# Router map shared between DVE and ACT, fewer descriptor writes on POOL during the router, and a reordered last feed-forward stage

### What is the reference?

```python
x = x + _L0_gnn_ref(_layernorm(x), edge_index, ...)   # segment sum over edges, then 4 dense layers 256-512-1024-512-256
x = x + _L0_ffn_ref(_layernorm(x)[None], router_w, w1, w2, w3)[0]
x = x + _L1_gnn_ref(_layernorm(x), ...)               # attention over edges, 4 heads of 64
x = x + _L1_ffn_ref(_layernorm(x)[None], ...)[0]      # dense 256-1024-256 with gelu, for the top half by a router logit

def _L0_ffn_ref(x, router_w, w1, w2, w3):             # 8 experts, 2 per node
    logits = flat @ router_w.T
    probs = jax.nn.softmax(logits, axis=-1)
    topk_probs, topk_idx = jax.lax.top_k(probs, 2)
    topk_probs = topk_probs / (sum(topk_probs) + 1e-09)
    h = jax.nn.silu(h1) * h3                          # h1, h3 = flat by w1[e], w3[e], 682 wide
    out = sum over the two experts of gate * (h by w2[e])
```

### What does the change do?

In the router, the one-hot matrix `ohr` of rounds 1, 3 and 4 is made by ACT (ten Square activations and a Relu of one minus that) in place of a DVE comparison. The logits lie in two PSUM banks (15 and 10 blocks), and the best two are found in two parts. Six weight pieces in place of twelve are split beside the logits, and the other six between the end of the map and the first expert tile. The node numbers are computed ahead of the logits; the tile-to-expert list behind the map rounds. Buffers of the map lie where the raw weights of expert 7 go, whose load as a whole now waits for the end of the map. Of the edge records, 264 are written during the dense layers and 16 in the router. In the last stage `norm` of a later group moves into the gelu stretch, the exponential comes ahead of the copies, and DVE interleaves evacuations with the pieces of `fold`, which is cut in three.

```diff
-        EDGES_EARLY = 248
-        EDGES_ROUTER = 32
+        EDGES_EARLY = 264
+        EDGES_ROUTER = 16
...
         def load_expert(sp, e):
+            if e == X - 1:
+                sp.wait_ge(s_where, 1)
...
-        M = at("M", 31 * KB, [PB, NB * K2, X])
+        M = at("M", 189 * KB, [PB, NB * K2, X])
...
+            NF = 15
+            psL = [psHT[1][0:PB, 0:NF * X].rearrange("p (b e) -> p b e", e=X),
+                   psY[0:PB, 0:(NB - NF) * X].rearrange("p (b e) -> p b e", e=X)]
...
+            BY_ACT = (1, 3, 4)
...  scalar, router
-                        if b >= NB - SOON:
-                            half_w(b - (NB - SOON))
+                        if b >= NB - PIECES:
+                            half_w(b - (NB - PIECES))
...
+                for q, n in enumerate(BY_ACT):
+                    for j in range(JC):
+                        nc.scalar.activation(apart[:, j, :], iota[0:PB, :], ACT.Square, scale=-1.0,
+                                             bias=place3f[:, 0, JC * n + j:JC * n + j + 1]).then_inc(s_apart, 1)
+                    act.wait_ge(s_apart, JC * (q + 1))
+                    if n >= 2:
+                        act.wait_ge(s_map, n - 1)
+                    nc.scalar.activation(ohr[:, n % 2, :, :], apart[:, :, :], ACT.Relu, scale=-1.0,
+                                         bias=ones3[0:PB, 0:1]).then_inc(s_ohra, 1)
...
                 act.wait_ge(s_where, 1)
+                for n in range(PIECES, SOON):
+                    half_w(n)
                 halves_x(0, 0)
...  vector, router
-                for n in range(SOON):
-                    half_w(n)
-                dve.wait_ge(s_xn2st, 160)
-                dve.wait_ge(s_lg, NB)
+                dve.wait_ge(s_k3, 1)
...              (the node numbers)
+                for n in range(PIECES):
+                    half_w(n)
+                best_two(0)
+                best_two(1)
...
-                    nc.vector.tensor_tensor(ohr[:, n % 2, :, :], ..., ALU.is_equal).then_inc(s_valr, 1)
+                    if n not in BY_ACT:
+                        nc.vector.tensor_tensor(ohr[:, n % 2, :, :], ..., ALU.is_equal).then_inc(s_ohr, 1)
...
+                for n in range(PIECES, SOON):
+                    half_w(n)
                 halves_x(0, 0)
...  scalar, last stage
-                        if c == 0 and m == 3:
-                            norm(1)
+                        if c < 4 and m == 3:
+                            norm(c + 1)
+                    if c < 3:
+                        lifted(c + 2)
                     if c < 4:
                         high_x(3 * c + 3)
                         high_x(3 * c + 4)
                     if c < 3:
-                        lifted(c + 2)
-                        spread(c + 2)
+                        twice(c)
                     if c < 4:
                         high_x(3 * c + 5)
                     if c < 3:
-                        norm(c + 2)
-                    if c < 5:
+                        spread(c + 2)
+                    if c in (3, 4):
                         twice(c)
...  vector, last stage
+                    if c < 3:
+                        unit(c + 2)
+                        low_x(3 * c + 3)
+                        lower(b0)
+                        fold(c + 2)
+                        low_x(3 * c + 4)
+                        lower(b0 + 1)
+                        stats6(c + 2)
+                        lower(b0 + 2)
+                        low_x(3 * c + 5)
+                        scales6(c + 2)
+                        lower(b0 + 3)
+                        continue
```

More of the change, by code:

```diff
@@ L238, in program @@
         s_halves = sem("s_halves")
-        s_tick = [sem("s_tick_act"), sem("s_tick_dve"), sem("s_tick_pe"), sem("s_tick_sp")]
+        s_tick = [sem("s_tick_act"), sem("s_tick_dve"), sem("s_tick_pe")]
         GRP = [(q, min(4, NB - q)) for q in range(0, NB, 4)]
@@ L564, in program @@
         s_raw = [sem(f"s_raw{e}") for e in range(X)]
-        s_last = sem("s_last")
         s_ex = sem("s_ex")
@@ L573, in load_expert @@
             for j in range(2):
-                if e == X - 1 and j == 1:
-                    sp.wait_ge(s_ex, 1)
                 sp.dma_start(raw[:, e * PIECES + 4 + j, :].rearrange("p (k c) -> p k c", c=D),
                              a["L0_ffn_w2"][e].rearrange("(k p) c -> p k c", p=128)[:, 3 * j:3 * j + 3, :]).then_inc(
-                                 s_raw[e] if e < X - 1 or j == 0 else s_last, 16)
+                                 s_raw[e], 16)
         ZIN = [accT, z1, z2, z1]
@@ L883, in program @@
         ones3 = at("ones3", 56 * KB + 512, [128, PB])
-        M = at("M", 31 * KB, [PB, NB * K2, X])
-        T = at("T", 31 * KB + 1600, [PB, NB * K2, X])
-        top = at("top", 31 * KB + 3200, [PB, NB, X])
-        topi = at("topi", 31 * KB + 4000, [PB, NB, X], U32)
+        M = at("M", 189 * KB, [PB, NB * K2, X])
+        T = at("T", 189 * KB + 1600, [PB, NB * K2, X])
+        top = at("top", 189 * KB + 3200, [PB, NB, X])
+        topi = at("topi", 189 * KB + 4000, [PB, NB, X], U32)
+        vals = at("vals", 189 * KB + 4800, [PB, NB * K2, 3], F16)
+        node = at("node", 189 * KB + 5120, [PB, 3, NB])
+        apart = at("apart", 31 * KB, [PB, 10, 128], F16)
         JC = 10
@@ L891, in program @@
         valt = at("valt", 42 * KB + 2240, [PB, 2, JC, 3, T2], F16)
-        vals = at("vals", 52 * KB, [PB, NB * K2, 3], F16)
-        node = at("node", 52 * KB + 320, [PB, 3, NB])
         place3 = at("place3", 52 * KB + 640, [PB, 2, NB * K2], I32)
@@ L944, in program @@
         s_valr = sem("s_valr")
+        s_place = sem("s_place")
+        s_apart = sem("s_apart")
+        s_ohr = sem("s_ohr")
+        s_ohra = sem("s_ohra")
         s_map = sem("s_map")
@@ L998, in _ @@
                                                 base=0, pattern=[[1, PB]], channel_multiplier=-1))
-                pool.sem_inc(s_k3, 1)
-                nc.gpsimd.iota(person[:, :], pattern=[[0, 1]], base=0, channel_multiplier=1,
-                               allow_small_or_imprecise_dtypes=True)
+                ch.step(nc.gpsimd.iota(person[:, :], pattern=[[0, 1]], base=0, channel_multiplier=1,
+                                       allow_small_or_imprecise_dtypes=True))
                 ch.step(nc.gpsimd.iota(spare[:, :], pattern=[[0, 1]], base=N + 1, channel_multiplier=1,
                                        allow_small_or_imprecise_dtypes=True))
+                pool.sem_inc(s_k3, 1)
                 nd = xn2_d.rearrange("(b p) d -> p b d", p=PB)
@@ L1053, in half_w @@
                 def half_w(n):
-                    act.wait_ge(s_raw[n // PIECES], 64 if n < (X - 1) * PIECES else 48)
-                    if n == X * PIECES - 1:
-                        act.wait_ge(s_last, 16)
+                    act.wait_ge(s_raw[n // PIECES], 64)
                     if n >= 2:
@@ L1069, in _ @@
                         nc.scalar.activation(xTf[:, b % 2, :, :], psT3[b % 2][:, :, 0:PB], ACT.Copy).then_inc(s_xt3, 1)
-                        if b >= NB - SOON:
-                            half_w(b - (NB - SOON))
+                        if b >= NB - PIECES:
+                            half_w(b - (NB - PIECES))
                 act.wait_ge(s_gx, 1)
                 nc.scalar.activation(top[:, :, :], top[:, :, :], ACT.Exp).then_inc(s_gxe, 1)
+                act.wait_ge(s_place, 1)
+                act.wait_ge(s_k3, 1)
+                for q, n in enumerate(BY_ACT):
[7 more added lines that the diff above has]
+                                         bias=ones3[0:PB, 0:1]).then_inc(s_ohra, 1)
+                    act.wait_ge(s_ohra, q + 1)
                 def halves_x(t, i):
@@ L1157, in half_w @@
                                                    ALU.mult, ALU.subtract).then_inc(s_elo, 1)
-                for n in range(SOON):
-                    half_w(n)
-                dve.wait_ge(s_xn2st, 160)
-                dve.wait_ge(s_lg, NB)
-                ch.step(nc.vector.tensor_copy(lg[:, :, :], psL[:, :, :]))
+                dve.wait_ge(s_k3, 1)
                 ids = iota[0:PB, 0:NB]
                 ch.step(nc.vector.tensor_scalar(node[:, 0, :], ids, float(PB), person[0:PB, :], ALU.mult, ALU.add))
-                ch.step(nc.vector.tensor_scalar(node[:, 1, :], node[:, 0, :], FOLD - 0.5, None, ALU.is_gt))
+                ch.mark(nc.vector.tensor_scalar(node[:, 1, :], node[:, 0, :], FOLD - 0.5, None, ALU.is_gt))
                 ch.step(nc.vector.tensor_scalar(node[:, 2, :], node[:, 0, :], -2.0, FOLD - 2.0, ALU.mult, ALU.add))
@@ L1171, in _, with best_two @@
                                               node[:, 0, :].unsqueeze(2).to_broadcast([PB, NB, K2])))
[L1172 to L1176, removed]
+                for n in range(PIECES):
+                    half_w(n)
+                def best_two(part):
+                    bs = range(NF) if part == 0 else range(NF, NB)
+                    ps = slice(bs[0], bs[-1] + 1)
```

(75 more changed lines are left out.)

1 line of the change is left out of this document (removed).

### What does the profiler show before the change?

How to read it: one execution, slowest core, us unless ns; L and a number is a source line. 1 busy time by engine, 2 the same in 40 slices (tenths; PEclk the granted TensorE clock), 3 DMA queues, 4 the chain that set the end, 5 groups by cost and what they waited for, 6 DMA issues and landing times. The chain is left out here.

```text
span 2231.6 us, 36642 instructions
## 1 busy us (share of the span) xinstructions
PE 1826.7 (82%) x9636; PEld 1301.8 (58%) x9637; DVE 1377.4 (62%) x3195; ACT 658.0 (29%) x1301; POOL 1365.6 (61%) x1358
## 2 busy tenths in 40 slices
PE   2888889998899798754899999748878888884888
PEld 2766667776344344652666666546655556663666
DVE  7676654444665686886633333247777777776666
ACT  4000000000455665632633333232111111112764
POOL 3777777774377776456666666527777777773000
PEclk8555555555899799855999999967999998986899
DMA  8333333332000301090222222251111111122002
GB/s 243 101 105 104 103 104 106 104 105 73 1 1 1 59 1 56 27 343 20 35 39 39 38 38 39 28 131 27 29 29 28 29 29 28 29 28 7 1 1 59
DMA packets 95358, 132.05 MB, mean 59 GB/s; under 512 B 34959, under 2 KB 66334, under 8 KB 95293
## 3 DMA queue, kind: packets, MB, share of 16 engines
q0 software_dynamic: 57312, 87.64, 18.0%
q1 hardware_dynamic: 37981, 43.65, 6.7%
HBM read 109.24 MB, written 21.96 MB: 59 GB/s over the span
## 5 line engine op out<-in xcount | busy, mean ns | idle before, releaser
L597 POOL DMA_INDIRECT rec_d<-rec,posd x392 | 414.1, 1056 | 168.1 <-issue 125.6
L1640 POOL DMA_INDIRECT g<-tab_d,recs x416 | 395.6, 951 | 163.6 <-issue 126.5
L497 PE MATMUL psA<-oh,G 128*128 128x128 f32 x1568 | 440.0, 445 | 65.5 <-DMA G<-xn_d,gat_i 33.4
L312 POOL DMA_INDIRECT G<-xn_d,gat_i x392 | 376.8, 961 | 146.1 <-issue 136.8
L497 PEld LDWEIGHTS psA<-oh,G 128*128 128x128 f32 x1568 | 348.8, 311 | 156.6 <-issue 98.1
L1789 PE MATMUL psS<-vv,oh 128*125 128x260 f32 x832 | 284.1, 486 | 97.3 <-DVE acc L1721 94.4
L841 PE MATMUL psZ<-z,W 128*128 (+1 forms) x1344 | 264.0, 359 | 26.0 <-DVE z L740 26.0
L1789 PEld LDWEIGHTS psS<-vv,oh 128*125 128x125 f32 x832 | 156.2, 220 | 196.0 <-DVE acc L1721 169.8
L447 DVE TENSOR_TENSOR accT<-accT,psA 128x256 f32 x392 | 165.0, 421 | 167.0 <-PE psA L497 141.0
L643 ACT ACTIVATE z<-psZ,vec 128x500 f32 (+2 forms) x112 | 70.8, 634 | 638.6 <-PE psZ L834 528.9
L841 PEld LDWEIGHTS psZ<-z,W 128*128 128x128 f16 x1344 | 124.5, 98 | 165.6 <-issue 38.4
(11 more groups left out here) (318 smaller groups left out, 2434.6 us busy)
## 6 DMA issues: line engine op xcount, KB each, us to landing
raw<-in_L_ffn_w SPq DMA_DIRECT2D x16, 682.0 KB, 11.6
g<-tab_d,recs POOLq DMA_INDIRECT x416, 2.5
G<-xn_d,gat_i POOLq DMA_INDIRECT x392, 2.7
rec_d<-rec,posd POOLq DMA_INDIRECT x392
raw<-in_L_ffn_w SPq DMA_DIRECT2D x16, 384.0 KB, 12.1
wst<-in_L_gnn_W SPq DMA_DIRECT2D x9, 512.0 KB, 6.9
x<-in_x SPq DMA_DIRECT2D x5, 560.0 KB
xn_d<-x SPq DMA_DIRECT2D x5, 560.0 KB
```

The lines of the kernel that those rows point to most:

```text
L312: pool.indirect_dma_start(out=G[:, i, :], out_offset=None, in_=xn_d, in_offset=bass.IndirectOffsetOnAxis(ap=gat_i[:, t:t + 1], axis=0)).th ...
L497: last = nc.tensor.matmul(psA[i // 2][:, i % 2, h, :], G[:, i, 128 * h:128 * (h + 1)], oh[:, i, :], start=True, stop=True)
L597: pool.indirect_dma_start(out=rec_d.rearrange("p (t r) -> (p t) r", r=2), out_offset=bass.IndirectOffsetOnAxis(ap=posd[:, t:t + 1], axis=0 ...
L1640: pool.indirect_dma_start(out=g3[:, n % BODY, j, :], out_offset=None, in_=tab_d, in_offset=bass.IndirectOffsetOnAxis(ap=recs[:, t, 1:2], a ...
```

### What were the times without the change?

| engine | busy us | share | instructions |
|---|---|---|---|
| PE (matmul) | 1826.7 | 82% | 9636 |
| PEld (weight load) | 1301.8 | 58% | 9637 |
| DVE | 1377.4 | 62% | 3195 |
| ACT | 658.0 | 29% | 1301 |
| POOL | 1365.6 | 61% | 1358 |

### What happened to the run time?

The kernel now needs 1.2% less time.

The changed kernel takes 2211.27 us (median of 4 runs, 2210.61 to 2212.96) against 2238.27 us before: 27.0 us less, ratio 0.9881 with a 95% interval of 0.9864 to 0.9898. The two profiled executions lie closer together, with spans of 2231.6 and 2211.2 us, because that of before, at 2233.31 us, was 5 us quicker than its median.

The account below looks back on a forecast made before the run. PE is at its limit in neither stretch: it waits for DVE's serial chain and POOL in the router, for DVE's evacuations in the last stage. 2238.2 - 12 (router) - 10 (last stage) = 2216 us, range 2208 to 2228.

Parts of the forecast that it names:

- worst case: Router and last stage: slower activations, expert 7 load and normalisation give back all 22 us, ending at 2244 us; slower 0.02.
- POOL's queue between map and gather: Router: with 16 records instead of 32 the queue empties long before the map, so 7.5 us between map and gather go.
- Three one-hot rounds on ACT: Router chain: three comparisons of 1.47 us leave DVE, 4.2 us gained after overlap, if ACT keeps pace.
- Logits earlier, node numbers and expert list off the path: Router: logits end earlier and node numbers and expert list leave the path, about 4.5 us gained.
- Six weight pieces behind the map: Router: six pieces of 0.89 us, 5.4 us, stand behind the map; the gather hides about half, 3 us charged.
- the load of expert 7: Router: this load now starts with the first gather, 1 us more charged.
- The 16 records added earlier fit into POOL's idle time there.: Edge records moved ahead of the router: claimed to fit into POOL's idle time, with no charge.
- The last stage: Interleaving removes most of PE's evacuation waits in three chunks, 12 us, and some input wait; net 10 us after normalisation delay.
- The normalisation in the gelu stretch: Last stage: it delays ACT by about 2.5 us in chunk 3 and part of that in chunks 1 and 2.
- The strongest way to the other side: ACT's 33 activations slower than DVE rounds, expert 7 load delaying the gather, normalisation starving the down product: 2244 us.

### Why was the prediction right, and where its terms were not?

The forecast was 2216 us, with a range of 2208 to 2228 us; the kernel took 2211.27 us. Direction and range were right. The larger cause of the 27 us is that in the last stage DVE evacuates PE's down product between the pieces of its other work instead of behind them: with the last stage's edits alone the kernel went from 2239.28 to 2222.44 us, 16.8 us, and with DVE's order alone put back in the changed kernel 17 to 20 of its 27 us were gone. The rest, 10.7 us by the difference of two ratios to the kernel before and uncertain by about 5 us, is put down to the router, where the chain up to the map and the queue of POOL behind it got shorter (11.7 us in the stage by the traces, of which 5.7 us were lost again ahead of it in the profiled execution).

That the time fell well inside the range is in part luck. Two errors pointed in opposite directions: the last stage gave 5.5 to 6.8 us more than forecast, and up to 5 us were lost ahead of the router where nothing was charged. With that loss removed the kernel took 2205.05 us, below the range. The forecast's worst case also has a slip: giving back all 22 us ends at 2238 us, not at 2244 us.

- **POOL's queue between map and gather, put at 7.5 us.** It fell from 7.5 to 0.85 us, 6.7 us, and the reason given, a queue that is empty long before the map, is what the trace shows: the last of the 16 records ended at 1002.65 us, 4.9 us before the rounds that had held one up for 19.4 us. It was not the only way to that gain. With 32 records put back no record took more than 2.3 us in the rounds, the gather went out 2.9 us behind the map, and the kernel took 2210.86 us, no slower. There the list of experts, moved behind the rounds, kept the stall away: with that list ahead of them again one record stood for 5.07 us. The forecast did not see that edit's part.
- **Three one-hot rounds on ACT, put at 4.2 us.** Right: with all five on DVE the ratio rose from 0.9881 to 0.9898, 3.8 us, though the two intervals overlap. ACT took 3.0 us for ten squares and 1.4 us for the Relu, and kept ahead of DVE: in every round PE waited for DVE's product, not for ACT.
- **Logits earlier, node numbers and expert list off the path, put at 4.5 us.** From the router's start to the slots' places, 58.4 us became 55.1 us, 3.3 us, and the list added 1.4 us: 4.7 us. The three edits behind this were not run apart.
- **Six weight pieces behind the map, charged 3 us, and the load of expert 7, charged 1 us.** The sum was near, 3.4 us (from the gather's issue to the first expert product 5.2 us became 8.6 us), but the shares were wrong. The gather itself took 6.42 us instead of 2.95 us, and with that load moved behind the fourth tile it took 2.93 us again with the weight pieces still beside it. They were hidden under the slow gather; with the gather fast they cost 1.3 us.
- **"The 16 records added earlier fit into POOL's idle time there."** This was the wrong step. POOL had been idle for 23.07 us, the 16 records took 25.15 us, and the barrier at the stage's end opened only 3.57 us after POOL's last record. All engines stood for 5.15 us instead of 0.32 us; in four other profiles with 264 early records they stood for 0.94 to 3.08 us. With 260 early records instead of 264 the pause was 0.33 us and the kernel took 2205.05 us.
- **The last stage, put at 10 us.** The mechanism was right, the term too small: 15.5 us between the traces, 16.8 us with the stage alone. The forecast took 12 us for PE's waits in three chunks; they measured 3.89, 4.76 and 5.12 us, 13.8 us, and are gone. What it left out is that PE, having stood for 4 us, went on at a lower granted clock. The 48 down matmuls behind the three waits took 8.03, 7.09 and 8.09 us, and without the waits 5.46, 5.45 and 5.46 us, 6.8 us less in all. The granted clock over them was 0.67, 0.76 and 0.66 before and 1.00 after, where 0.50 is the level of 1.2 GHz and 1.00 that of 2.4 GHz. Shorter new waits of PE in the same chunks (0.35 to 1.5 us each) took part of this back.
- **The normalisation in the gelu stretch, charged about 2.5 us in chunk 3.** The charge is visible there: from the start of chunk 3's up product to the end of PE's wait in it, 16.3 us became 18.6 us. Behind that wait, 3.33 us, another 2.55 us were lost that nobody charged, as the granted clock fell to 0.50 over the next 24 matmuls. Moving the normalisation back changed little (2207.86 us, ratio 0.9867, not slower nor clearly faster), because PE now comes so early that by the traces it is in the way at either place.

The strongest way to the other side that was named, ACT too slow for the rounds, the load in the way of the gather and the down product starved by the normalisation, happened in one of its parts, the load, for 3.5 us.

### What carries over to other kernels?

A PE wait of a few microseconds in the middle of dense work costs more than its length: count also the matmuls behind it at the lower granted clock, here 1.5 to 2.6 us for each wait of 3.3 to 6.0 us. Work put into an engine's idle time ahead of a common barrier has to end before the others do by as much as the barrier takes to open after that engine's last transfer, 3.6 to 4.1 us here; four records fewer of 16 were the difference between a pause of 0.9 to 5.2 us and none. When several edits of one change could each explain a gain, put them back one at a time before one of them gets the credit: here half the records and the moved list each kept POOL's queue free. Before a long transfer is tied to the same event as a small one that is on the path, look at which of the two is needed first.

### What did the runs show of the hardware that was not expected?

- A POOL indirect DMA can be shut out by a train of DVE instructions across their boundaries, for 19.42 us over five rounds and for 5.07 us until DVE's first wait for an operand. In three other kernels with the same number of records, where the rounds stood directly behind a wait, records got in throughout, nearly all of them ending 0.91 to 0.93 us after the start of a DVE instruction. The train that shut one out followed with no wait on the last of three small instructions; why that matters, and whether it is the reason, is open.
- Four transfers queued by SyncE, 2.1 MB in all, at the moment of a gather of 128 rows of 1 KB slowed it from 2.93 to 6.42 us, from its issue to PE's first use of the rows.
- After POOL's last scatter of a stage the next stage began 3.57 to 4.05 us later (five profiles in which POOL was the last; in a sixth it was done 3.90 us before, and nothing waited for it). Where POOL had been done for 5.97 us or more it began 0.3 us after DVE's last instruction. The records land about 2.1 us after their issue; what fills the rest was not looked into.
- Behind a PE wait of 3.33 us the granted clock over the next 5.4 us was 0.50; behind waits of 3.89, 4.76 and 5.12 us it was 0.67, 0.76 and 0.66 over the next 7 to 8 us; behind one of 2.52 us it stayed at 1.00.
